# A recommender tower with nine one-hot tables and the two tiles' transposes half a step apart

### What does this kernel compute?

```python
e = stack([tbl_0[ids[:, 0]], ..., tbl_25[ids[:, 25]]], axis=1)   # (2048, 26, 128)
combined = concatenate([dense[:, None, :], e], axis=1)           # (2048, 27, 128)
inter = einsum('bnd,bmd->bnm', combined, combined)               # (2048, 27, 27)
z = concatenate([dense, inter[:, triu_i, triu_j]], axis=1)       # strict upper triangle, 351
h = concatenate([z, dense], axis=1)                              # (2048, 607)
h = maximum(h @ W_top1 + b_top1, 0)                              # 512
h = maximum(h @ W_top2 + b_top2, 0)                              # 256
y = h @ W_top3                                                   # (2048, 1)
```

### What does the change do?

There are nine hot tables in place of eight (the ninth has 1250 rows, ten chunks), and 17 gathered ones. A hot table is read so that each partition holds a block of consecutive rows. The one-hot matrices go through one ring of ten units of two chunks, with a wait per unit in place of one per table. The loads of tables and weights go through five places, two of them in the second tile's `rows` buffer, which its first gathers therefore wait for. The first tile's transposes for the next step stand between the products and layer 1 of a step, the second tile's at the step's end, with hot tables in between. VectorE copies groups 1 and 3 of each tile, ScalarE groups 0, 2 and 4. `pairs` has a buffer for each tile, and results are stored step by step.

```diff
+PAIR = 2
+RING = 10
...
+    UNITS = [(h, c) for h in range(HOT) for c in range(0, CH[h], PAIR)]
+    IDS_EARLY = 4
+    ON_VECTOR = (1, 3)
...
-    VISITS = [("T", side, q) for side in range(SIDES) for q in range(len(GROUPS))] \
-        + [("hot", 0, m) for m in range(len(LOTS))]
+    LATE = range(3, len(LOTS) - 1)
+    VISITS = [("hot", 0, 0), ("T", 0, 0), ("T", 0, 1), ("hot", 0, 1)] \
+        + [("T", 0, q) for q in range(2, len(GROUPS))] + [("hot", 0, 2)] + [("hot", 0, m) for m in LATE] \
+        + [("T", 1, 0), ("T", 1, 1), ("hot", 0, len(LOTS) - 1)] + [("T", 1, q) for q in range(2, len(GROUPS))]
+    BANK = [n % NT for n in range(len(VISITS))]
...
-        onehot = [sb(f"onehot{o}", [P, OH_CHUNKS[o], SB], fp32r) for o in range(OH)]
+        onehot = sb("onehot", [P, RING, PAIR, SB], fp32r)
...
+        PLACE_OF = [A, B_, SCRATCH, STAGE, A, B_, SCRATCH] + [STAGE] * (HOT - 7)
+        IN_ROWS = 6
...
-            return (hot[h].rearrange("(c p) d -> p c d", p=R), h % TABLE_PLACES,
+            return (hot[h].rearrange("(p c) d -> p c d", p=R), place,
...
+            def load_ids(f, tables, loaded):
+                sp.dma_start(ids_wide[:, tables[0]:tables[1], :],
+                             hot_ids[bass.ds(f, 1), tables[0]:tables[1], :].rearrange("a h s -> (a h) s")
+                             .partition_broadcast(P)).then_inc(loaded, 16)
...
                         pool.wait_ge(idx_loaded, 16)
+                        pool.wait_ge(split_ready, IN_ROWS)
...
+                for u in units_of(h):
+                    pe.wait_ge(onehot_ready, f * U + (u + 1))
+                    for n in range(PAIR):
+                        c = UNITS[u][1] + n
+                        for x in range(2):
+                            last = nc.tensor.matmul(o, table[h][x][0:R, c, :], onehot[0:R, u % RING, n, :],
+                                                    start=c == x == 0, stop=c == CH[h] - 1 and x == 1)
+                    last.then_inc(onehot_used, 1)
...
+            def step(i, more=True):
+
+                f = i + 1
+                products(i, 0)
+                products(i, 1)
+                if more:
+                    hot_table(f, 0)
+                transpose_pairs(i, 0)
+                if more:
+                    hot_table(f, 1)
+                transpose_pairs(i, 1)
+                if more:
+                    transpose_groups(f, 0, (0, 1))
+                    hot_tables(f, (2, 3))
+                    transpose_groups(f, 0, range(2, len(GROUPS)))
+                layer1(i)
+                if more:
+                    hot_tables(f, (4, 5))
+                layer2(i)
+                if more:
+                    hot_table(f, 6)
                 layer3(i)
...
+                if more:
+                    hot_tables(f, range(7, LOTS[-1][0]))
+                    transpose_groups(f, 1, (0, 1))
+                    hot_tables(f, LOTS[-1])
+                    transpose_groups(f, 1, range(2, len(GROUPS)))
...
             def triangle(i, side):
                 dve.wait_ge(gram_full, i * SIDES + (side + 1))
                 if side:
-                    dve.wait_ge(bankZ_full, i * SIDES + side)
+                    dve.wait_ge(pairs_ready, i * SIDES + side)
...
+            def step(i, more=True):
+                f = i + 1
+                if more:
+                    onehots(f, range(0, first))
                 triangle(i, 0)
...
                 triangle(i, 1)
...
+                if more:
+                    onehots(f, range(first, first + 2))
+                pairs_low(i, 0)
+                if more:
+                    onehots(f, range(first + 2, first + 4))
+                pairs_low(i, 1)
+                if more:
+                    copy_group(f, dve, nc.vector.tensor_copy, 0, ON_VECTOR[0])
+                    onehots(f, range(first + 4, third))
+                    copy_group(f, dve, nc.vector.tensor_copy, 0, ON_VECTOR[1])
+                    onehots(f, range(third, second))
                 split_hidden1(i)
...
+                if more:
+                    dense_parts_of(f, 0)
+                    onehots(f, range(second, last_lot))
+                    copy_group(f, dve, nc.vector.tensor_copy, 1, ON_VECTOR[0])
+                    onehots(f, range(last_lot, U))
+                    copy_group(f, dve, nc.vector.tensor_copy, 1, ON_VECTOR[1])
+                    dense_parts_of(f, 1)
...
-N_HOT = 8
+N_HOT = 9
```

More of the change, by code:

```diff
@@ L64, in dlrm_tower, with units_of, units_through @@
     CH = [t.shape[0] // R for t in hot]
[L65 to L70, removed]
-    NT = 3
-    VISITS = [("T", side, q) for side in range(SIDES) for q in range(len(GROUPS))] \
-        + [("hot", 0, m) for m in range(len(LOTS))]
-    BANK = [n % NT for n in range(SIDES * len(GROUPS))] \
-        + [NT - 1 if m == len(LOTS) - 1 else m % 2 for m in range(len(LOTS))]
+    assert all(t.shape[0] % R == 0 and c % PAIR == 0 for t, c in zip(hot, CH))
+    PER_LOT = 512 // SB
+    LOTS = [range(h, min(h + PER_LOT, HOT)) for h in range(0, HOT, PER_LOT)]
+    UNITS = [(h, c) for h in range(HOT) for c in range(0, CH[h], PAIR)]
+    U = len(UNITS)
+    IDS_EARLY = 4
+    ON_VECTOR = (1, 3)
+    def units_of(h):
+        return [u for u, unit in enumerate(UNITS) if unit[0] == h]
+    def units_through(h):
+        return units_of(h)[-1] + 1
+    NT = 3
+    LATE = range(3, len(LOTS) - 1)
+    VISITS = [("hot", 0, 0), ("T", 0, 0), ("T", 0, 1), ("hot", 0, 1)] \
+        + [("T", 0, q) for q in range(2, len(GROUPS))] + [("hot", 0, 2)] + [("hot", 0, m) for m in LATE] \
+        + [("T", 1, 0), ("T", 1, 1), ("hot", 0, len(LOTS) - 1)] + [("T", 1, q) for q in range(2, len(GROUPS))]
+    assert sorted(VISITS) == sorted([("T", s, q) for s in range(SIDES) for q in range(len(GROUPS))]
+                                    + [("hot", 0, m) for m in range(len(LOTS))])
+    BANK = [n % NT for n in range(len(VISITS))]
     per_step = [BANK.count(k) for k in range(NT)]
-    before_loop = [BANK[-len(LOTS):].count(k) for k in range(NT)]
+    transposed = [sum(1 for v, b in zip(VISITS, BANK) if v[0] == "T" and b == k) for k in range(NT)]
     def visit(i, what, side, q):
@@ L93, in filled @@
         k = BANK[n]
-        return k, i * BANK[:SIDES * len(GROUPS)].count(k) + BANK[:n + 1].count(k)
-    def on_scalar(side, q):
-        return (q + side) % 2 == 0
+        return k, i * transposed[k] + sum(1 for v, b in zip(VISITS[:n + 1], BANK) if v[0] == "T" and b == k)
     ctx = ExitStack()
@@ L132, in dlrm_tower @@
         b2s = sb("b2s", [P, M2])
[L135 to L141, removed]
+        stage = sb("stage", [P, max(max(CH) * D, 2 * H1, SIDES * PLACES + SB)])
+        pairs = [stage[:, s * PLACES:(s + 1) * PLACES] for s in range(SIDES)]
+        y_row = stage[0:1, SIDES * PLACES:SIDES * PLACES + SB]
+        rows_flat = rows[1][:, :, :].rearrange("p n d -> p (n d)")
+        A, B_, SCRATCH, STAGE, HID2 = range(5)
+        places = [rows_flat[:, 0:8 * D], rows_flat[:, 8 * D:16 * D], scratch[:, :], stage[:, :],
+                  hid2[:, :, :].rearrange("p m b -> p (m b)")]
+        PLACE_OF = [A, B_, SCRATCH, STAGE, A, B_, SCRATCH] + [STAGE] * (HOT - 7)
+        IN_ROWS = 6
         bankT = [pb(f"bankT{k}") for k in range(NT)]
@@ L187, in dlrm_tower @@
         dense_t = dense.rearrange("(t p) d -> t p d", p=P)
+        out_t = out.rearrange("(t b) a -> t a b", b=SB)
         def tables_part(h):
-            cd = CH[h] * D
-            return (hot[h].rearrange("(c p) d -> p c d", p=R), h % TABLE_PLACES,
-                    places[h % TABLE_PLACES][0:R, 0:cd].rearrange("p (c d) -> p c d", d=D),
+            place = PLACE_OF[h]
+            return (hot[h].rearrange("(p c) d -> p c d", p=R), place,
+                    places[place][0:R, 0:CH[h] * D].rearrange("p (c d) -> p c d", d=D),
                     [table[h][x][0:R, :, :] for x in range(2)])
@@ L202, in dlrm_tower @@
         SPLITS = [tables_part(h) for h in range(HOT)] + [
[L203 to L207, removed]
+            weights_part(w_pairs[:, 0:half, :], SCRATCH, [wp[x][:, 0:half, :] for x in range(2)], H1),
+            weights_part(w_pairs[:, half:C, :], HID2, [wp[x][:, half:C, :] for x in range(2)], H1),
+            weights_part(w2, SCRATCH, [w2s[x][:, :, :] for x in range(2)], H2),
+            weights_part(w_dense, STAGE, [wd[x][:, :] for x in range(2)], H1)]
         WHOLES = len(SPLITS)
@@ L249, in load_whole, with refill, refill_late @@
                 sp.dma_start(view, source).then_inc(staged[place], 16)
+            def refill(f):
+                k, count = filled(f, 0, 0)
+                sp.wait_ge(bankT_full[k], count)
+                load_dense(f + 1, 0)
+                sp.wait_ge(onehot_ready, f * U + units_through(IDS_EARLY - 1))
+                load_ids(f + 1, (0, IDS_EARLY), ids_early_loaded)
+            def refill_late(f):
+                sp.wait_ge(onehot_ready, f * U + U)
+                load_ids(f + 1, (IDS_EARLY, HOT), ids_late_loaded)
```

(248 more changed lines are left out.)

89 lines of the change are left out of this document (45 added, 44 removed).

### Where does the old version spend its time?

One profiled execution on the slowest core, in us unless ns is written; L12 is line 12 of the kernel. 1 busy time (PEld: TensorE's weight loads), 2 busy tenths in 40 slices (PEclk: granted clock), 3 DMA queues, 4 the chain that ended last, 5 costly groups with the idle time before them and its releaser, 6 DMA issues.

```text
span 470.4 us, 14167 instructions
## 1 busy us (share of the span) xinstructions
PE 345.7 (73%) x6112; PEld 311.7 (66%) x6112; DVE 286.3 (61%) x808; ACT 123.3 (26%) x189; POOL 275.4 (59%) x295
## 2 busy tenths in 40 slices
PE   0306447235998699869986998699869985998466
PEld 0206346234996599659965997499749974997465
DVE  2137466125955598469845984599459955985221
ACT  1012136100225022502250225023501360126002
POOL 6727603777306777677767775777677757771000
PEclk9999677855999799979998899889988999899659
DMA  3954560442103722361124223921262229210000
GB/s 97 106 141 137 133 214 25 80 124 54 28 2 68 123 55 55 64 128 53 50 61 118 67 56 57 118 70 50 62 99 85 56 57 107 82 50 17 4 3 1
DMA packets 29461, 34.79 MB, mean 74 GB/s; under 512 B 5705, under 2 KB 24323, under 8 KB 29443
## 3 DMA queue, kind: packets, MB, share of 16 engines
q1 hardware_dynamic: 20228, 15.66, 20.0%
q0 software_dynamic: 9216, 18.89, 14.4%
HBM read 34.52 MB, written 0.01 MB: 73 GB/s over the span
## 4 chain that ended last, share of the span: by engine, by line
PE 62%; DMA 12%; DVE 9%; issue 8%; ACT 7%; SPq 2%; ACTq 0%; DVEq 0%
PE bankT L321 24%; DMA stages<-in_tbl 9%; PE bankH L365 7%; PE bankH L351 6%; PE bankH L366 6%; PE gram L351 6%; PE bankH L367 6%; ACT featT L439 4%; PE bankT L337 4%; DMA square<-in_tbl 3%; PE bankZ L360 3%; DVE featT L439 2%; DVE square L563 2%; DVE pairsT_low L577 2%; PE bankH L397 2%
## 5 line engine op out<-in xcount | busy, mean ns | idle before, releaser
L290 POOL DMA_INDIRECT rows<-in_tbl,idx x288 | 274.6, 954 | 149.3 <-issue 85.0
L544 DVE TENSOR_SCALAR onehot<-ids_wide,row_no 125x256 fp32r<-125x256 int32 x528 | 162.7, 383 | 29.3 <-DMA ids_wide<-in_hot_ids 22.2
L321 PE MATMUL bankT<-onehot,table_high 125*128 125x256 f32 x528 | 136.7, 297 | 48.0 <-DVE table_low L530 44.9
L321 PEld LDWEIGHTS bankT<-onehot,table_high 125*128 125x128 f32 x528 | 106.4, 202 | 52.7 <-DVE table_low L530 32.7
L321 PE MATMUL bankT<-onehot,table_low 125*128 125x256 f32 x528 | 134.7, 293 | 0.0
L321 PEld LDWEIGHTS bankT<-onehot,table_low 125*128 125x128 f32 x528 | 106.7, 202 | 0.0
L439 DVE COPY featT<-bankT 128x512 f32<-128x512 f32 (+1 forms) x40 | 44.6, 1133 | 40.1 <-PE bankT L337 39.5
L461 ACT COPY featT<-bankT 128x256 f32<-128x256 f32 x64 | 38.2, 715 | 88.6 <-PE bankT L321 88.6
L337 PE MATMUL bankT<-ident,rows 128*128 128x128 f32 x304 | 45.5, 286 | 12.4 <-ACT featT L461 3.3
L337 PEld LDWEIGHTS bankT<-ident,rows 128*128 128x128 f32 x304 | 34.2, 145 | 22.8 <-issue 14.3
L439 ACT COPY featT<-bankT 128x512 f32<-128x512 f32 (+1 forms) x40 | 44.5, 1157 | 7.3 <-PE bankT L337 7.0
(11 more groups left out here) (52 smaller groups left out, 337.8 us busy)
## 6 DMA issues: line engine op xcount, KB each, us to landing
ids_wide<-in_hot_ids SPq DMA_DIRECT2D x7, 1024.0 KB, 16.4
rows<-in_tbl,idx POOLq DMA_INDIRECT x288, 2.5
stages<-in_tbl SPq DMA_DIRECT2D x3, 500.0 KB
rows<-in_dense SPq DMA_DIRECT2D x16, 64.0 KB, 1.8
hid_whole<-in_tbl SPq DMA_DIRECT2D x2, 500.0 KB
square<-in_tbl SPq DMA_DIRECT2D x2, 500.0 KB
ids_wide<-in_hot_ids SPq DMA_DIRECT2D x1, 896.0 KB, 20.9
stages<-in_tbl SPq DMA_DIRECT2D x1, 625.0 KB
```

The lines of the kernel that those rows point to most:

```text
L290: nc.gpsimd.indirect_dma_start(rows[side][:, slot, :], None, cold[f][:, :], bass.IndirectOffsetOnAxis(ap=idx[:, i * SIDES + side, f:f + 1] ...
L321: last = nc.tensor.matmul(o, table[h][x][0:R, c, :], onehot[h % OH][0:R, c, :], start=c == x == 0, stop=c == CH[h] - 1 and x == 1)
L544: last = nc.vector.tensor_scalar(onehot[h % OH][0:R, c, :], ids_wide[0:R, h, :], row_no[0:R, c:c + 1], None, ALU.is_equal)
```

### What were the times without the change?

| | before |
|---|---|
| median of 3 runs | 471.88 us (470.77 to 474.6) |
| the profiled execution's own time | 472.24 us |
| its span in the trace | 470.4 us |
| granted TensorE clock, mean | 0.883 |
| PE busy | 345.7 us (73%), 6112 matmuls |
| DVE busy | 286.3 us (61%) |
| POOL busy | 275.4 us (59%) |
| ACT busy | 123.3 us (26%) |
| HBM read | 34.52 MB, 73 GB/s over the span |

### What happened to the run time?

Run time went up by 11.1%.

| | before | after |
|---|---|---|
| median | 471.32 us (470.67 to 474.6, 4 runs) | 524.86 us (522.13 to 526.25, 4 runs) |
| ratio to before, 95% interval | | 1.1113 [1.1054, 1.1172] |
| the profiled execution's own time, its span | 472.24, 470.4 us | 525.26, 523.5 us |
| first products of the first step (chain) | 83.8 us | 84.75 us |
| a step in the middle of the loop | 47.7 us | 58.5 us |

A forecast was written before the change was run, and what follows sets the result against it. The prediction took TensorE to bound the step, with GpSimd close behind. First products at 62 us, seven steps of 45.5, a 13.3 us hole and 38.5 us after summed to 432 us, between 417 and 448.

The forecast's parts named there:

- one hole of 13.3 us: First pass of the loop: the idle stretch seen in the kernel before should stay, 13.3 us.
- the end: After the loop, mostly the last step: 38.5 us, against 39.4 us for what remains in the kernel before.
- the start: Before the first step: longer contiguous reads and fewer staging waits bring first products to 62 us, from 83.8.
- The step that failed: Steady loop step: one-hot products and next-step transposes fill TensorE's gaps, taking 45.5 us a step, from 47.7.
- 43.5 us of work and 2 us of waits: Loop step: full overlap would give 43.5 us; one new stall and small bank waits make it 45.5 us.
- The gaps: TensorE's roughly 6 us idle a step, waiting for bank copies and VectorE, filled by one-hot products and next-step transposes.
- the stall for the ninth table's one-hots: Loop step: VectorE copies the second tile's group 1 before the ninth table's five units; TensorE waits 2 to 3 us.
- seven staging places with fewer waits: Before the first step: seven places for table loads mean fewer waits, part of first products at 62 us.
- longer reads: Before the first step: tables read in blocks of rows give longer contiguous reads, part of first products at 62 us.
- the ninth table relieves GpSimd: Loop step: GpSimd falls from 36 gathers, some 45 us, to 34 gathers, 42.5 us, no longer near the limit.
- The slower rival: Loop step: ring, banks and VectorE's order cause mutual waits, 51 us a step, about 493 us in all; slower 0.04.

### Why was the prediction wrong?

The prediction was 432 us, faster; the kernel took 524.9 against 471.3 us. The sum was: products begin at 62 us, seven steps of 45.5 us and one hole of 13.3 us, 38.5 us for the end. In the changed kernel's trace the start is 84.75 us, the seven steps with whatever holes they have 403.8 (57.7 each), and the end 35.0.

- **The step that failed: 45.5 us a step, with a hole of 13.3 us that is paid once.** The prediction had TensorE idle in a step only for VectorE, ScalarE and the banks. The one idle stretch without such a releaser, in the first pass, it took as a cost of that pass and did not ask for its cause. In the changed kernel, TensorE waits for its own instructions in each pass: 8 or 9 packets of 16 KB, 256 instructions each, move on the instruction queue, and TensorE stops after every 128 matmuls of `products`, 12.3 us a step. The single hole of 13.3 us is gone, with stops of 1.2 to 1.6 us in the first pass. This is the main cause of the outcome. With 56 throw-away transposes ahead of the loop, which leave the loop as it is and change only where in such a block of 256 its code begins, the changed kernel took 449.5 us, where the kernel before took 470.1 on the same chip; with 83 of them the kernel before took 607.8 us. So neither the new order nor the ninth table nor the body's length alone is the cause. The old body of 1,561 instructions is read again in each pass when it touches 8 blocks and stays when it touches 7, and the new one of 1,630 likewise. Of the change's own lines, those ahead of the loop did it as much as those in it: they add 122 instructions, and by the count the longer body, begun where the old one did, would have ended at 1,714, in its seventh block.
- **The step time was near without this, in part by luck.** With the loop's code in place the six passes behind the first take 273.9 us, 45.65 each, against 45.5 predicted. But the prediction made that of 43.5 us of work and 2 us of waits; measured are 41.8 and 3.9. The work is less at a granted clock of 0.96 to 1.00 of full speed, where the kernel before had 0.93 (the changed kernel 0.82 to 0.85), and the prediction had no term for that. The gaps are filled as argued (6.2 us of idle time in a step before), and the stall for the ninth table's one-hots behind VectorE's copy is there, at 1.7 us in place of 2 to 3; with eight tables the last table's wait is as long (1.8 us).
- **The start was mis-sized.** 62 us was predicted and 84.75 came. One ground was seven staging places with fewer waits; but by the program the tables go through four places after as before. The other was longer reads: up to the products the queues moved 12.22 MB in 5,081 packets at 145 GB/s, against 9.78 MB in 12,084 packets at 128 GB/s before the first transposes of the kernel before. Far fewer packets, but only 13% more bytes per second and 25% more bytes. GpSimd's wait of 22.9 us for six splits looks like the culprit in the chain; with that wait taken away (and a ring of 8 units for room) products began at 85.2 us and the time stayed at 449.7 us. Which of loads and splits one would have to shorten was not tried.
- **That the ninth table relieves GpSimd was right, but bought no shorter step.** With nine tables and the loop's code in place, GpSimd waited 9.3 us for TensorE in five steps, with eight 0.6 us. The steps are 44.8 to 46.1 us with nine and 45.4 to 46.1 with eight, and TensorE waited for gathered rows in neither. The whole took 437.5 us with eight tables, 12 us less than with nine.
- **The slower rival had the wrong mechanism.** It made steps of 51 us by mutual waits of TensorE and VectorE; the steps were about 58 us, by code supply, with TensorE's waits for VectorE and ScalarE at about 3 us.
- **The end** was put at 38.5 us and took 35.0.

So a change worth about 4.5% (449.5 against 470.1 us) was hidden under a loss of some 75 us that comes from where its code lies, and not from the order of its work.

### What carries over to other kernels?

Count the instructions of a loop body and the blocks of 256 it touches, from where it begins, before judging a change to it. In the profile, look for packets of the instruction queue after the first pass and for idle time put down to "issue" (the engine waited for nothing that the profile shows) that recurs every 256 instructions. A stop seen once, in the first pass, can become a price for each pass: that of 13.3 us in the kernel before came back as 13.1 to 15.9 us in all later passes when its body was shifted. When a change is much slower than its rows say, shift the code without touching the loop: it is one line, and shows whether the place of the code matters.

### What did the runs show of the hardware?

TensorE's loop bodies that touch 7 blocks of 256 instructions were read once and stayed for all later passes (ends at 1,645, 1,692 and 1,759 instructions behind their first block's start; no instruction packet in the loop after its first pass). Those that touch 8 were read again in every pass (ends at 1,811 and 1,836; 66 packets in all). The limit thus lies between 1,759 and 1,811; that it is the end of the seventh block, 1,792, fits the 16 KB packets but was not narrowed down further. The Trainium skill ("Runtime: NRT & Kernel Launch", section "Instruction fetch mechanics") gives TensorE 2,048 instructions, which is 8 such blocks, and says that no instruction cache benefits from spatial locality. By these runs a loop of 7 blocks does stay; the measurement decides.

In the changed kernel's steps, by the chain of work, a block costs a stop of 1.3 to 3.0 us within the short matmuls of `products`, and 3.5 to 4.1 us stand before their first. In the shifted kernel before, one stop in each pass is 11.6 to 15.9 us, about 5 us behind the issue of a 1 MB load; that the load causes it is likely but not shown.
